# The output projection's and the router's inputs are turned by DMA and no longer by TensorE's transposes

### What does this kernel compute?

```python
# cross retention (16 heads of 16): q from layernorm(x), k and v from the context
ret = einsum(q @ k.T * decay_mask, v)
ret = (ret - mean) / sqrt(var + eps)            # group norm by head
x = x + tanh(g_xattn) * ((ret * silu(query @ g_w.T + g_b)) @ out_w.T + out_b)
# mixture of experts on the second norm's rows
xt = layernorm(x).reshape(T, D)
probs = softmax(xt @ Wg)                        # 8 experts, the best 2 of each row
h = gelu(xt @ Wu[e]); y = h @ Wd[e]             # for the chosen experts, F = 512
shared = gelu(xt @ W1) @ W2
x = x + tanh(g_ffn) * (shared + weighted sum of y)
```

### What does the change do?

`y` and `xn2` are split in SBUF, in row layout, into hi (ACT) and lo (DVE): buffers `yh` and `x2h`, laid over a part of the expert weights' buffer that the first block doesn't use. One DMA transpose each, on the queue of SP, writes both parts turned: into `ys`, and into `XT`. The four PE transposes of a tile and the reads of their result from PSUM are gone. ACT's and DVE's two splits stand at other places in their lists. SP's loop is written out, so that the transposes have constant addresses.

```diff
+            yh = WFH[:, N1 + 17, :].rearrange("p (a n) -> p a n", a=2)
+            x2h = WFH[:, N1 + 18, :].rearrange("p (a n) -> p a n", a=2)
...
 # SP, at the end of a step
+                    t = tile_of(X2T)
+                    if t is not None:
+                        sp.wait_ge(x2_lo, t.at(1, 1))
+                        sp.dma_start_transpose(XT[:, t.at(1)].rearrange("p a k n -> p (a k) n"),
+                                               x2h.rearrange("p a n -> p (a n)")).then_inc(x2_turned, 16)
+                    t = tile_of(YT)
+                    if t is not None:
+                        sp.wait_ge(y_lo, t.at(1, 1))
+                        wait(sp, outp, t.at(1))
+                        sp.dma_start_transpose(ys[:, :, :, :].rearrange("p a k n -> p (a k) n"),
+                                               yh.rearrange("p a n -> p (a n)")).then_inc(y_turned, 16)
...
 # ACT, first in a step
+                        act.wait_ge(xn2_done, t.at(1, 1))
+                        wait(act, x2_turned, t.at(16))
+                        nc.scalar.activation(x2h[:, 0], xn2[:, t.slot(4), 0:D], ACT.Copy).then_inc(x2_hi, 1)
...
 # ACT, behind the copy of QT
+                        act.wait_ge(y_done, y_t.at(1, 1))
+                        wait(act, y_turned, y_t.at(16))
+                        nc.scalar.activation(yh[:, 0], y[:, y_t.slot(2), :], ACT.Copy).then_inc(y_hi, 1)
...
-                        nc.scalar.activation(ys[:, 0], bY[:, 0:D].rearrange("p (k n) -> p k n", k=KC),
-                                             ACT.Copy).then_inc(y_hi, 1)
-                    if r is not None:
-                        nc.scalar.activation(XT[:, bass.ds(r.at(1), 1), 0].rearrange("p o k n -> p (o k n)"),
-                                             bY[:, D:2 * D], ACT.Copy).then_inc(x2_hi, 1)
...
 # DVE, ahead of the output projection's result
+                        dve.wait_ge(x2_hi, t.at(1, 1))
+                        vec.tensor_tensor(x2h[:, 1], xn2[:, t.slot(4), 0:D], x2h[:, 0], ALU.subtract
+                                          ).then_inc(x2_lo, 1)
...
 # DVE, ahead of the first mask of the scores
+                        dve.wait_ge(y_hi, v.at(1, 1))
+                        vec.tensor_tensor(yh[:, 1], y[:, v.slot(2), :], yh[:, 0], ALU.subtract).then_inc(y_lo, 1)
...
 # DVE, at the end of the step
-                        vec.tensor_tensor(ys[:, 1], bY[:, 0:D].rearrange("p (k n) -> p k n", k=KC), ys[:, 0],
-                                          ALU.subtract).then_inc(y_lo, 1)
...
-                        vec.tensor_tensor(o[:, :, 1].rearrange("p o k n -> p (o k n)"), bY[:, D:2 * D],
-                                          o[:, :, 0].rearrange("p o k n -> p (o k n)"), ALU.subtract
-                                          ).then_inc(x2_lo, 1)
...
 # PE
                     t = tile_of(OUT)
                     if t is not None:
-                        pe.wait_ge(y_lo, t.at(1, 1))
+                        pe.wait_ge(y_turned, t.at(16, 16))
+                        wait(pe, x2_done, t.at(1))
...
                     t = tile_of(ROUTE)
                     if t is not None:
-                        pe.wait_ge(x2_lo, t.at(1, 1))
+                        pe.wait_ge(x2_turned, t.at(16, 16))
+                        wait(pe, rk_done, t.at(1))
...
-                            z = nc.tensor.transpose(bY[:, D + P * k:D + P * k + P], xn2[:, r.slot(4), P * k:P * k + P],
-                                                    const("ident"))
...
-                            z = nc.tensor.transpose(bY[:, P * k:P * k + P], y[:, t.slot(2), P * k:P * k + P],
-                                                    const("ident"))
```

More of the change, by code:

```diff
@@ L271, in build @@
             ss_done = sem("ss_done")
-            yt, x2t = sem("yt"), sem("x2t")
+            y_turned, x2_turned = sem("y_turned"), sem("x2_turned")
             y_hi, y_lo, x2_hi, x2_lo = sem("y_hi"), sem("y_lo"), sem("x2_hi"), sem("x2_lo")
@@ L288, in build, with steps @@
                 4, 3, 2, 1, 0, -1, -2, -3, -4, -4, -5, -6, -6)
-            def steps(eng, step, before={}):
+            def steps(eng, step, before={}, looped=True):
                 def straight(s):
                     step(lambda k: Idx(s + k) if 0 <= s + k < T else None, s)
-                for s in range(FIRST, LOOP[0]):
+                for s in range(FIRST, LOOP[0] if looped else LAST + 1):
                     if s in before:
@@ L299, in steps @@
                     straight(s)
+                if not looped:
+                    return
                 with eng.Fori(0, (LOOP[1] - LOOP[0]) // UNROLL) as i:
@@ L395, in step @@
                                      ).then_inc(ctx_in[t.slot(2)], 16)
-                steps(sp, step, {FIRST + 1: constants, FIRST + 2: rotations, 2: spare_rows})
+                    t = tile_of(X2T)
[9 more added lines that the diff above has]
+                                               yh.rearrange("p a n -> p (a n)")).then_inc(y_turned, 16)
+                steps(sp, step, {FIRST + 1: constants, FIRST + 2: rotations, 2: spare_rows}, looped=False)
             @block.gpsimd
@@ L524, in step @@
                         nc.scalar.activation(QT[:, :, :], bQT[:, :, :], ACT.Copy).then_inc(qt_out, 1)
+                    y_t = tile_of(YT)
+                    if y_t is not None:
+                        act.wait_ge(y_done, y_t.at(1, 1))
+                        wait(act, y_turned, y_t.at(16))
+                        nc.scalar.activation(yh[:, 0], y[:, y_t.slot(2), :], ACT.Copy).then_inc(y_hi, 1)
                     u = unit_of(tile_of, s, 1)
@@ L563, in step @@
                                              stage[:, u.slot(2), :], ACT.Copy).then_inc(w_hi, 1)
-                    r, t = tile_of(X2T), tile_of(YT)
-                    if r is not None:
[L567 to L570, removed]
-                        nc.scalar.activation(ys[:, 0], bY[:, 0:D].rearrange("p (k n) -> p k n", k=KC),
-                                             ACT.Copy).then_inc(y_hi, 1)
-                    if r is not None:
-                        nc.scalar.activation(XT[:, bass.ds(r.at(1), 1), 0].rearrange("p o k n -> p (o k n)"),
-                                             bY[:, D:2 * D], ACT.Copy).then_inc(x2_hi, 1)
                     t = tile_of(PV)
@@ L777, in step @@
                                           cxs[:, t.slot(2), 0], ALU.subtract).then_inc(cx_lo, 1)
+                    v = tile_of(YT)
+                    if v is not None:
+                        dve.wait_ge(y_hi, v.at(1, 1))
+                        vec.tensor_tensor(yh[:, 1], y[:, v.slot(2), :], yh[:, 0], ALU.subtract).then_inc(y_lo, 1)
                     c = tile_of(SCORE)
@@ L785, in step @@
                         dve.wait_ge(g_done, t.at(1, 1))
-                        wait(dve, yt, t.at(1, -1))
+                        wait(dve, y_lo, t.at(1, -1))
                         vec.tensor_tensor(y[:, t.slot(2), :], ret, G[:, t.slot(4), :], ALU.mult
@@ L895, in shared_expert @@
                         pe.wait_ge(w_lo, 4)
-                        pe.wait_ge(x2_lo, d + 1)
+                        pe.wait_ge(x2_turned, 16 * d + 16)
                         h = f_hT[d % 2].rearrange("p (f n) -> p f n", f=FC)
@@ L948, in step @@
                     if t is not None:
-                        pe.wait_ge(y_lo, t.at(1, 1))
+                        pe.wait_ge(y_turned, t.at(16, 16))
+                        wait(pe, x2_done, t.at(1))
                         if tile_of(ROUTE) is not None:
-                            pe.wait_ge(x2_lo, tile_of(ROUTE).at(1, 1))
+                            wait(pe, rk_done, tile_of(ROUTE).at(1))
                         three(bY[:, 0:D], [(ys[:, 0, k], ys[:, 1, k], *wa("out", k)) for k in range(KC)], last=False)
@@ L1004, in step @@
                             z.then_inc(pvt if r else pvh, 1)
[L1006 to L1016, removed]
-                            z = nc.tensor.transpose(bY[:, D + P * k:D + P * k + P], xn2[:, r.slot(4), P * k:P * k + P],
-                                                    const("ident"))
-                        z.then_inc(x2t, 1)
                     if p is not None:
@@ L1025, in step @@
                         z.then_inc(pv, 1)
-                    if t is not None:
-                        pe.wait_ge(y_done, t.at(1, 1))
-                        for k in range(KC):
-                            z = nc.tensor.transpose(bY[:, P * k:P * k + P], y[:, t.slot(2), P * k:P * k + P],
-                                                    const("ident"))
-                        z.then_inc(yt, 1)
                     if w is not None:
```

### Where does the old version spend its time?

One profiled execution on the slowest core, in us unless ns is written; L12 is line 12 of the kernel. 1 busy time (PEld: TensorE's weight loads), 2 busy tenths in 40 slices (PEclk: granted clock), 3 DMA queues, 4 the chain that ended last, 5 costly groups with the idle time before them and its releaser, 6 DMA issues. The chain is left out here.

```text
span 667.6 us, 21498 instructions
## 1 busy us (share of the span) xinstructions
PE 596.3 (89%) x6626; PEld 474.6 (71%) x6627; DVE 450.8 (68%) x1659; ACT 385.1 (58%) x976; POOL 427.1 (64%) x427
## 2 busy tenths in 40 slices
PE   1788989999999999997799499999999999999993
PEld 0567777777777777776689389967777777777772
DVE  6567899999999999997577466654444444444440
ACT  4566665555554555454454276656666666666671
POOL 4579899999999999999773100003665555555554
PEclk9999999999999999998899799999999999999997
DMA  7232212211221122100011397236889778787874
GB/s 268 64 120 65 75 40 65 66 40 55 63 63 43 52 63 63 40 18 33 34 41 43 112 308 221 77 94 125 130 134 146 131 127 134 128 133 128 134 113 56
DMA packets 82373, 64.20 MB, mean 96 GB/s; under 512 B 44403, under 2 KB 74995, under 8 KB 81909
## 3 DMA queue, kind: packets, MB, share of 16 engines
q1 hardware_dynamic: 69012, 45.57, 26.3%
q0 software_dynamic: 13296, 17.83, 16.2%
HBM read 32.04 MB, written 24.02 MB: 84 GB/s over the span
## 5 line engine op out<-in xcount | busy, mean ns | idle before, releaser
L1234 POOL DMA_INDIRECT out<-yb,xg x71 | 111.9, 1576 | 143.3 <-DMA out<-X 72.2
L418 POOL TENSOR_TENSOR pout<-pin,pexp 128x2 f32<-128x2 f32 x78 | 124.6, 1608 | 22.2 <-DVE pin L761 21.6
L1500 PE MATMUL yD<-WFH,hs 128*128 (+1 forms) x728 | 134.1, 273 | 0.9 <-issue 0.6
L1500 PE MATMUL yD<-WFL,hs 128*128 (+1 forms) x364 | 99.2, 273 | 0.0
L1468 PE MATMUL uA<-WFH,xgs 128*128 x284 | 96.1, 379 | 1.1 <-DVE WFL L1386 1.1
L467 POOL DMA_INDIRECT rows_by_expert<-xn,posi x64 | 65.3, 1020 | 22.3 <-issue 14.8
L1500 PEld LDWEIGHTS yD<-WFH,hs 128*128 128x128 f16 x728 | 71.2, 98 | 8.8 <-issue 1.5
L1351 DVE TENSOR_TENSOR hk<-g,hk 128x256 f16<-128x256 f32 x71 | 30.2, 426 | 62.4 <-ACT hk L1249 61.5
L1367 DVE TENSOR_TENSOR hs<-hT,hs 128x256 f16<-128x256 f32 x71 | 30.2, 425 | 50.1 <-ACT hs L1270 49.4
L1263 ACT ACTIVATE g<-uA 128x512 f32<-128x512 f32 x71 | 42.4, 597 | 34.1 <-PE uA L1468 33.9
L558 ACT ACTIVATE rT<-bR 128x256 f32<-128x256 f32 x32 | 12.3, 383 | 79.1 <-PE bR L1000 79.1
(11 more groups left out here) (208 smaller groups left out, 1846.0 us busy)
## 6 DMA issues: line engine op xcount, KB each, us to landing
xg<-rows_by_expert SPq DMA_DIRECT2D x71, 130.0 KB, 2.3
stage<-wf_in SPq DMA_DIRECT2D x36, 256.0 KB, 3.8
X<-x_in SPq DMA_DIRECT2D x32, 128.0 KB, 2.6
ctxb<-ctx_in SPq DMA_DIRECT2D x32, 128.0 KB, 2.4
out<-X SPq DMA_DIRECT2D x32, 128.0 KB, 2.9
hs<-hk SPq DMA_TRANSPOSE x71, 3.4
out<-yb,xg POOLq DMA_INDIRECT x71, 4.2
rows_by_expert<-pad_in SPq DMA_DIRECT2D x8, 130.0 KB, 3.3
```

The source lines that it names most:

```text
L418: nc.gpsimd.tensor_tensor(pout[:, m.slot(2), a:b], pin[:, m.slot(2), a:b], pexp[:, a:b], ALU.pow).then_inc(done, 1)
L1234: pool.indirect_dma_start(out_d[:, :], bass.IndirectOffsetOnAxis(ap=xg[:, j % RX, TK:TK + 1].bitcast(I32), axis=0), yb[:, j % YB, :], None ...
L1500: z = mm(yD[p.slot(2)][:, :], st, mo, start=k == 0 and q_ == 0, stop=k == FC - 1 and q_ == 2)
```

### How fast was the old version?

| what | value |
|---|---|
| time, median of 3 (lowest to highest) | 666.79 us (665.34 to 666.93) |
| profiled execution: its own time, its span | 669.51 us, 667.6 us |
| busy over the span: PE, DVE, ACT, POOL | 89%, 68%, 58%, 64% |
| 120 to 200 us: PE, DVE, ACT, POOL busy of 80.00 us | 74.83, 74.15, 43.55, 74.59 us |
| 200 to 290 us: PE, DVE, ACT, POOL busy of 90.00 us | 84.09, 84.00, 49.16, 84.01 us |
| 345 to 355 us: PE, DVE, ACT, POOL busy of 10.00 us | 9.31, 8.14, 4.95, 5.55 us |
| share of the DMA engines, 120 to 200 us | 0.20 |

### What happened to the run time?

Run time went up by 0.86%.

| | before | after |
|---|---|---|
| time, median of 5 runs (lowest to highest) | 666.93 us (665.34 to 669.48) | 673.03 us (670.50 to 675.00) |
| ratio to before, 95% interval | | 1.0086 (1.0051 to 1.0121) |
| profiled execution: its time, its span | 669.51, 667.6 us | 675.00, 673.2 us |
| mean granted clock of the profiled execution | 0.978 | 0.968 |

The account below looks back on a forecast made before the run. The prediction took POOL to bound the first block's steady step, so 20 and more steps give nothing; about 2.5 us gained in the last steps, where PE sets the pace, led to 664.5 us, between 659 and 673.

Parts of the forecast that it names:

- POOL sets the step and never waits for another engine: First block's steady loop: POOL, about 93% busy, has only issue gaps before scatters, 0.47 us a step; its step is full.
- PE's lighter list gives nothing in the loop: First block: PE sheds about 0.9 us a step, which turns into waiting; 20 and more steps give nothing.
- the 9.4 of the prediction: First block: the steady step was taken as about 9.4 us, with PE, DVE and POOL all about 93% busy.
- Nothing goes from POOL: First block's loop: the change takes no work off POOL, so PE's gain becomes waiting while POOL sets the pace.
- ACT and DVE keep as many splits as before: First block: the number of splits on ACT and DVE was said to stay unchanged.
- `y`'s way from one projection through the lo split and the DMA to the next: First block: 5.0 us through the lo split, 3.4 transpose, 0.4 hops; circle 8.8 us just fits the 9.4 us step.
- strongest way to the other side: First block: transpose takes 4.4 us or lo split delays scores; 28 steps add 11 us, giving 675 us; slower: 0.26.
- 2.5 us for the last steps of the block: First block's end, PE sets pace: four or five steps lose 0.6 us, one or two 0.3; together about 2.5 us.

### Why was the prediction wrong?

The main cause: the kernel took 673.03 us instead of 666.93 mostly because the change makes two DVE subtractions read both operands from SBUF, where one came from PSUM before, and these hold up POOL, which sets the pace of the loop. POOL's operation on the causal mask took 1.47 us on average instead of 1.27, its work a step 9.29 us instead of 9.01, and the step 9.77 us instead of 9.49; over 20 steps that is 5.6 of the 6.9 us that the loop lost in the traces. All but about 0.02 us a step of it lies in the operations that the two subtractions were seen to hold: the mask, the scatters and a sum of rotated queries. With one operand of the `xn2` subtraction read from PSUM again, at the same place and with the same DMAs, the mask took 1.28 us and the kernel 669.19 us, 3.8 less. With that subtraction moved to where POOL is at its scatters, and with PE's transposes put back as idle work, the 20 steps took 190.7 us, against 189.9 before and 196.8 after. The Trainium skill states this in "SBUF — State Buffer", section "Who interferes with whom": a DVE instruction with two SBUF inputs contends with a GpSimd instruction that reads SBUF. The trace agrees: 0.67 us for the held subtraction against 0.41 us, 1.53 us for the held mask against 1.27.

Point by point:

- That POOL sets the step and never waits for another engine was right, and it still held after, but for 0.3 us in 160. So was its consequence that PE's lighter list gives nothing in the loop: PE's busy time fell from 74.83 to 67.24 of 80 us without any gain. The step itself was 9.49 us and not the 9.4 of the prediction, which is the average over all 32 tiles; POOL's 9.01 us of operations and 0.47 of gaps fill it.
- The step that failed is "Nothing goes from POOL" together with "ACT and DVE keep as many splits as before": the sum put POOL's added time at nothing because its operations were the same in number and shape, and didn't ask where DVE's operands lie. The term should have been plus 0.28 us a step, 5.6 us over 20 steps: 0.20 on the mask, 0.05 on two scatters, 0.02 on the powers and 0.02 on the sum of rotated queries. Before the change POOL was busy for 74.59 of 80 us and its only gaps were those of issue, so any longer POOL operation had to show in the step one for one.
- The prediction had `y`'s way from one projection through the lo split and the DMA to the next at 8.8 us, within a step. That it fits was right: the transposes landed after 3.2 us (`y`) and 2.4 us (`xn2`), and in 160 us of the loop PE waited 0.5 us for them. Two idle transposes of the same size added to the kernel before left it at 665.97 us, ratio 0.9982 (0.9960 to 1.0003). The same section of the Trainium skill says that a DMA never contends with a compute engine; this run agrees, with POOL's mask at 1274 ns.
- The prediction's strongest way to the other side, a transpose of 4.4 us or scores held back by the new lo split, gave 675 us. That is near the 673.03 measured, but by luck: POOL waited for neither, and its own operations made the step longer.
- The prediction took off 2.5 us for the last steps of the block, where PE sets the pace. Its own terms, four or five steps at 0.6 us and one or two at 0.3, add up to 2.7 to 3.6 us. The gain came only in part. From the last `rT` copy (ACT's copy of a tile's retention result, once in a step) to the second block the trace after is 0.7 us shorter than before. There steps are shorter, and the latency of the DMA does show; PE's timeline after has it:

```profile
357.94 0.39 PE L871 MATMUL bY<-WAH,ys 128*128 128x256 f16 x2 [1.17 <-DMA ys<-WFH]
```

- The granted clock wasn't in the sum at all. In the trace after it fell twice in the loop, and the loop took 1.3 us beyond what the collisions explain; with PE's four transposes put back as idle work it stayed at 1.00 there, and the 20 steps took 195.1 us instead of 196.8. In the kernel with the `xn2` subtraction moved, the same idle work took the 20 steps from 194.7 to 190.7 us. In the timed runs this gave only 672.73 us against 673.03, and 670.60 against 671.32, with some PE time lost to the idle work at the end of the block. So what the clock costs end to end isn't settled.

What stays open: the losses don't add up exactly. The half of the change for `y` alone took 668.92 us (ratio 1.0025), the kernel with the `xn2` operand from PSUM 669.19 us (1.0030), and the whole change 673.03 (1.0086); the first two still collide in the scatter. A kernel that moves the `xn2` subtraction to where POOL is at its scatters had its mask at 1.28 us and its scatters at their old length, but took 671.32 us, and 670.60 with PE loaded. Its transpose then lands late at the end of the block, where PE waited 1.8 us for it in the second's trace, and the clock fell twice in the loop of the first's. So no run shows the whole loss won back: a kernel with neither collision nor late transpose wasn't tried.

### What carries over to other kernels?

When an engine that is full shares something with another, an operation on that other engine isn't priced by its own length: look at what it overlaps. Moving a DVE operand from PSUM to SBUF cost nothing here only where the operation met none of POOL's at a bad moment, and as the lists of DVE and POOL keep their phase from step to step, the collision came back in nearly every step. Before taking work off PE, check by the idle column of the groups which engine never waits; if it isn't PE, the best outcome in that stage is no change.

### What did the runs show of the hardware?

- A DVE subtraction with both operands in SBUF that starts up to 0.1 us ahead of an indirect DMA's issue on POOL makes that issue take 1.17 to 1.23 us instead of 0.97. When it starts 0.03 us ahead or less, either may be held: in some steps the subtraction grew, to 0.47 to 0.49 us from 0.42, and the scatter kept its 0.97 us. When it starts 0.30 to 0.36 us ahead, neither is.
- The hold is shorter than the subtraction. A start 0.03 us ahead adds 0.26 us to the scatter, one 0.09 us ahead adds 0.20, and one 0.02 us ahead adds 0.26 to the mask. So POOL goes on about 0.28 to 0.29 us behind the start of a subtraction that takes 0.41 us; this is an estimate from these rows.
- Very small DVE operations are held too. The comparison of 8 columns that makes `hot` takes 0.23 to 0.30 us when POOL issues a scatter beside it, and 0.65 us when it starts about 0.1 us behind POOL's sum of rotated keys (0.72 us), with whose end it ends: in the trace after, its mean over 120 to 280 us is 519 ns, against 244 ns before. The cast of two indices took 0.15 us alone and 0.29 to 0.62 us beside the same sum in the kernel before (once 0.72), and its mean went from 437 ns to 333 ns with the change, as DVE's list settled elsewhere. In the timeline of after:

```profile
148.77 0.72 POOL L473 TENSOR_TENSOR WFH<-QKC,swp 128x256 f32<-128x256 f32 x1
148.87 0.65 DVE L764 TENSOR_SCALAR hot<-c,xn 128x8 f16<-128x8 f32 x1
```

- PE's granted clock fell in the middle of a steady loop, twice each, in after and in the two other kernels that had the full change without idle work on PE; it stayed at 1.00 in the loops of before, of the kernel with idle DMAs, of the half change and of both kernels with idle transposes on PE. There is one trace of each kernel, so this is what these traces show and no rule.
